# A new order for the opening, own step lists for the last three iterations, and the last batch in halves

**Profiler page.** One profiled execution on the slowest core, in us unless ns is written; L12 is line 12 of the kernel. 1 busy time (PEld: TensorE's weight loads), 2 busy tenths in 40 slices (PEclk: granted clock), 3 DMA queues, 4 the chain that ended last, 5 costly groups with the idle time before them and its releaser, 6 DMA issues.

```text
span 1462.9 us, 35910 instructions
## 1 busy us (share of the span) xinstructions
PE 1352.3 (92%) x12330; PEld 601.3 (41%) x12330; DVE 1195.8 (82%) x2732; ACT 1154.1 (79%) x1252; POOL 734.9 (50%) x1060
## 2 busy tenths in 40 slices
PE   5789999999999999999999999999999999999852
PEld 3334444444444444444444444444444444444331
DVE  6657888889889888988888898888888888988643
ACT  0677888888888888888888888888888888888822
POOL 2324455555455465545545564554556455554333
PEclk9999999999999999999999999999999999999975
DMA  5445564565556556555654555555455456545320
GB/s 180 144 137 163 180 195 153 176 196 149 169 188 195 164 160 196 161 170 175 194 173 156 191 170 167 169 195 186 152 185 182 152 174 193 194 136 179 108 61 30
DMA packets 174541, 241.45 MB, mean 165 GB/s; under 512 B 28320, under 2 KB 145184, under 8 KB 174496
## 3 DMA queue, kind: packets, MB, share of 16 engines
q1 hardware_dynamic: 140160, 206.78, 44.9%
q10 hardware_dynamic: 34336, 34.08, 7.4%
HBM read 154.80 MB, written 69.21 MB: 153 GB/s over the span
## 4 chain that ended last, share of the span: by engine, by line
PE 57%; DVE 17%; POOL 13%; issue 6%; ACT 4%; DMA 1%; SPq 1%; DVEq 0%; POOLq 0%; ACTq 0%
PE heads_ps L644 20%; PE scores_ps L631 12%; PE misc_ps L565 8%; PE misc_ps L533 5%; PE misc_ps L584 4%; POOL y_sb L955 4%; DVE diagonal L1163 3%; PE misc_ps L544 3%; DVE ln_stats L1021 3%; DVE x L1101 3%; POOL q_hl L964 3%; ACT probs L839 2%; PE misc_ps L555 2%; POOL ln_rstd L929 2%; POOL ln_root L929 2%
## 5 line engine op out<-in xcount | busy, mean ns | idle before, releaser
L839 ACT ACTIVATE probs<-scores_ps 128x1024 f32<-128x1024 f32 x768 | 765.5, 1029 | 231.6 <-PE scores_ps L631 231.4
L644 PE MATMUL heads_ps<-probs,v_sb 128*32 128x512 f32 x4096 | 525.5, 603 | 2.3 <-DVE heads L1064 1.8
L1163 DVE TENSOR_TENSOR diagonal<-scores_ps,comp 128x1024 f32<-128x1024 f32 x256 | 311.1, 1215 | 79.8 <-PE scores_ps L631 79.8
L631 PE MATMUL scores_ps<-q_rep,k_rep 64*128 64x128 f16 (+2 forms) x5120 | 329.9, 252 | 30.1 <-ACT probs L839 19.8
L631 PEld LDWEIGHTS scores_ps<-q_rep,k_rep 64*128 64x128 f16 x5120 | 164.6, 94 | 391.1 <-ACT probs L839 196.2
L922 POOL TENSOR_TENSOR ln_neg_mean<-zero,ln_moments 128x4 f32<-128x4 f32 x128 | 38.7, 302 | 421.1 <-DVE ln_moments L1029 421.0
L846 ACT ACTIVATE probs<-diagonal 128x2048 f32<-128x2048 f32 x128 | 246.8, 1928 | 0.0
L964 POOL TENSOR_TENSOR k_hl<-weighted,k_hl 128x768 f16<-128x768 f32 x64 | 105.8, 1653 | 123.9 <-DVE k_hl L1082 123.9
L644 PEld LDWEIGHTS heads_ps<-probs,v_sb 128*32 128x32 f32 x4096 | 91.1, 108 | 168.6 <-issue 164.1
L1075 DVE SCALAR_TENSOR_TENSOR weighted<-misc_ps,edges 128x384 f32<-128x384 f32 x256 | 128.7, 544 | 37.4 <-PE misc_ps L544 30.9
L565 PE MATMUL misc_ps<-wo,heads_c 128*128 128x256 f32 x512 | 129.4, 396 | 7.4 <-POOL heads_c L969 7.4
(11 more groups left out here) (110 smaller groups left out, 1530.3 us busy)
## 6 DMA issues: line engine op xcount, KB each, us to landing
q_rep<-q_scratch SPq DMA_DIRECT2D x128, 384.0 KB, 4.0
k_rep<-k_scratch SPq DMA_DIRECT2D x256, 192.0 KB, 4.4
q_scratch<-q_hl SPq DMA_DIRECT2D x64, 384.0 KB, 2.9
k_scratch<-k_hl SPq DMA_DIRECT2D x64, 384.0 KB, 3.8
x_in<-in_L_attn_x_dram ACTq DMA_DIRECT2D x32, 512.0 KB, 4.1
heads_c<-heads SPq DMA_DIRECT2D x256, 64.0 KB, 2.3
x_res<-in_L_attn_x_dram ACTq DMA_DIRECT2D x32, 512.0 KB, 5.7
den_spread<-den_scratch SPq DMA_DIRECT2D x256, 64.0 KB, 2.3
```

The source lines that it names most:

```text
L631: ins = mm(scores_ps[:, place + par, at:at + n * P], k_rep[rows, pair, kv_, k_cols], q_rep[rows, pair, qv_, q_cols], start=True, stop=True)
L644: ins = mm(heads_ps[W32 * g:W32 * (g + 1), :], v_sb[:, b.slot, kt, at:at + W32], probs[:, quad % 2, g, kt, :], start=(kt == 0), stop=(kt = ...
L839: nc.scalar.activation(flat[:, :, at:at + S], scores_ps[:, place:place + 2, :], ACT.Exp, scale=EXP_SCALE).then_inc(off_probs, 1)
L1163: v.tensor_tensor(diagonal[:, quad % 2, 2 * two:2 * two + 2, :], scores_ps[:, place:place + 2, :], comp[:].rearrange("p t n -> p (t n)").u ...
```

**Timings so far.**

| | before |
|---|---|
| median of 3 runs | 1462.9 us (1462.45 to 1466.45) |
| the profiled execution: time, span | 1464.74 us, 1462.9 us |
| PE (TensorE matmul) busy | 1352.3 us, 92% |
| DVE (VectorE) busy | 1195.8 us, 82% |
| ACT (ScalarE) busy | 1154.1 us, 79% |
| POOL (GpSimd) busy | 734.9 us, 50% |
| mean DMA rate | 165 GB/s |
| chain that ended last, by engine | PE 57%, DVE 17%, POOL 13%, issue 6%, ACT 4% |

**Reference program.**

```python
def attention(x, Wq, Wk, Wv, Wo, W_down_kv, W_up_k, W_up_v):
    q, k, v = x @ Wq, x @ Wk, x @ Wv
    latent_kv = (k + v) @ W_down_kv
    k_rec, v_rec = latent_kv @ W_up_k, latent_kv @ W_up_v
    qh, kh, vh = heads(q), heads(k_rec), heads(v_rec)      # 16 heads of 16
    scores = clip(einsum('bhqd,bhkd->bhqk', qh, kh) * scale, -CLAMP, CLAMP)
    idx = jnp.arange(S, dtype=jnp.float32)
    decay = jnp.exp(-LAMBDA_DECAY * TIME_STEP * jnp.abs(idx[:, None] - idx[None, :]))
    attn = softmax(clip(scores * decay, -CLAMP, CLAMP))
    return einsum('bhqk,bhkd->bhqd', attn, vh) -> (B, S, 256) @ Wo

def ffn(x, weight):
    xh = x @ hadamard(256)
    xq = quantize_activations(xh)        # 4 bits, one scale per token
    wq = ternary(weight)                 # -1, 0, 1 times one scale per output row
    return jnp.einsum('bsi,oi->bso', xq, wq)

# x is (32, 512, 256) float32
x = x + layernorm(attention(layernorm(x)))
x = x + layernorm(ffn(layernorm(x)))
```

**Change tried.** The opening: the load of the feed-forward weight gets a semaphore of its own and is issued once x has landed; the second and third group of loads on SyncE are issued once the first group has landed. On VectorE the ternary weights, the tables of the diagonal blocks and the path choice move up, and the second q weighting moves behind the path choice. TensorE turns the ternary weights before k, and takes the norms before the second q. In the middle, single stages move to other steps of the iteration on TensorE, ScalarE and VectorE, and the lists of GpSimd and of the DMA issues are reordered. The last three iterations are replaced by one list for each engine, with seven PSUM banks in turn; in it the last batch goes from the normalizing of its heads to its store in two halves of two tiles, so each of its stages is issued twice on half of the columns. The parts of the stages that only put `b.rows`, `b.columns`, `b.tiles`, `b.done` or `bank_of(...)` in place of the full range are left out below.

```diff
-    def __init__(self, loop, offset, buffers):
-        self.loop, self.offset, self.buffers = loop, offset, buffers
+    def __init__(self, loop, offset, buffers, half=None, back=None):
+        self.loop, self.offset, self.buffers, self.half, self.back = loop, offset, buffers, half, back
+        self.rows = slice(0, 4) if half is None else slice(2 * half, 2 * half + 2)
+        self.columns = slice(128 * self.rows.start, 128 * self.rows.stop)
+        self.tiles = range(self.rows.start, self.rows.stop)
+        self.last_part = 1 if half is None else half
...
+    def done(self):
+
+        return self.number + 2 if self.half == 1 else self.number + 1
...
-    7: [("pv_end", 3, 3), ("lat", 0, 0)], 9: [("q", 0, 0), ("q", 0, 1)], 11: [("pv", 0, 0)], 13: [("x1T", 0, 0), ("x1T", 1, 0)],
-    15: [("pv", 0, 1), ("k", 0, 0), ("pv", 0, 2), ("k", 1, 0), ("pv", 0, 3)], 17: [("v", 0, 0), ("xh", 0, 0)],
-    19: [("xh", 1, 0), ("pv", 1, 0)], 21: [("pv", 1, 1), ("pv", 1, 2)], 23: [("q", 1, 0), ("q", 1, 1), ("pv", 1, 3)],
-    25: [("y", 0, 0), ("y", 0, 1)], 27: [("qintT", 0, 0), ("pv", 2, 0)], 29: [("y", 1, 0), ("y", 1, 1)],
-    31: [("pv", 2, 1), ("pv", 2, 2), ("pv", 2, 3)],
+    7: [("pv_end", 3, 3), ("lat", 0, 0)], 9: [("q", 0, 0), ("q", 0, 1)], 11: [("pv", 0, 0)],
+    13: [("x1T", 0, 0), ("x1T", 1, 0), ("pv", 0, 1)], 15: [("k", 0, 0), ("pv", 0, 2), ("k", 1, 0), ("pv", 0, 3)],
+    17: [("v", 0, 0), ("xh", 0, 0)], 19: [("xh", 1, 0), ("pv", 1, 0)], 21: [("pv", 1, 1), ("pv", 1, 2)],
+    23: [("q", 1, 0), ("q", 1, 1), ("pv", 1, 3)], 25: [("y", 0, 0), ("y", 0, 1)], 27: [("pv", 2, 0), ("qintT", 0, 0)],
+    29: [("y", 1, 0), ("y", 1, 1)], 31: [("pv", 2, 1), ("pv", 2, 2), ("pv", 2, 3)],
 }
 SCALAR_STEPS = {
-    4: [("load_x", 0)], 6: [("load_res", 0)], 14: [("x1T", 0), ("x1T", 1)], 15: [("z_apply", 0)], 17: [("z_apply", 1)],
-    18: [("z_apply", 2)], 21: [("z_apply", 3)], 22: [("round_x", 0), ("round_x", 1), ("round_x", 2), ("round_x", 3)],
-    28: [("qintT", 0)],
+    6: [("load_x", 0), ("load_res", 0)], 14: [("x1T", 0), ("x1T", 1), ("z_apply", 0)], 18: [("z_apply", 1)],
+    20: [("z_apply", 2), ("z_apply", 3)], 22: [("round_x", 0), ("round_x", 1), ("round_x", 2), ("round_x", 3)], 28: [("qintT", 0)],
 }
 VECTOR_STEPS = {
-    1: [("z", 0), ("z", 1)], 3: [("x1_make",), ("xT", 0)], 4: [("xT", 1), ("x1_stats",)], 7: [("x1_moments",), ("z_stats",)],
-    8: [("heads_end", 3), ("z_moments",), ("lat", 0)], 10: [("q_split", 0)], 13: [("x1_low", 0)],
-    14: [("x1_low", 1), ("k_split", 0), ("den_invert",), ("k_split", 1)], 17: [("v", 0), ("heads", 0), ("act_scales",)], 18: [("v", 1)],
-    21: [("x_stats",)], 23: [("x_moments",), ("quantize",), ("q_split", 1)], 26: [("heads", 1)], 28: [("y", 0)],
-    29: [("y", 1), ("y_stats",), ("y_moments",), ("heads", 2)],
+    0: [("z", 0), ("x1_make",), ("xT", 0)], 1: [("z", 1)], 4: [("xT", 1), ("z_stats",)], 6: [("x1_stats",)], 7: [("x1_moments",)],
+    9: [("heads_end", 3), ("z_moments",)], 10: [("q_split", 0)], 11: [("lat", 0)],
+    15: [("x1_low", 0), ("x1_low", 1), ("k_split", 0), ("den_invert",), ("k_split", 1)], 16: [("v", 0), ("heads", 0), ("act_scales",)],
+    22: [("v", 1), ("x_stats",), ("x_moments",), ("q_split", 1)], 27: [("heads", 1), ("quantize",)],
+    30: [("y", 0), ("y", 1), ("y_stats",), ("y_moments",)], 31: [("heads", 2)],
 }
-POOL_STEPS = ["x1_apply", "rstd4", ("q", 0), ("k", 0), ("k", 1), "add_out", "heads_normalize", "x_apply", "rstd2", ("q", 1)]
-SYNC_STEPS = [("own", "spread", 1), ("a", "gather_den"), ("a", "pack_den"), ("a", "compact", 1), ("a", "return_den"),
-              ("a", "spread_den"), ("pre", "store_k", 0), ("pre", "store_q", 0), ("pre", "spread", 0), ("pre", "store_k", 1),
-              ("c", "store_out"), ("own", "compact", 0), ("pre", "store_q", 1)]
+POOL_STEPS = ["x1_apply", "rstd4", ("q", 0), ("k", 0), ("k", 1), "add_out", "heads_normalize", ("q", 1), "x_apply", "rstd2"]
+SYNC_STEPS = [("own", "spread", 1), ("a", "gather_den"), ("a", "pack_den"), ("a", "compact", 1), ("pre", "store_q", 0),
+              ("a", "return_den"), ("a", "spread_den"), ("c", "store_out"), ("pre", "store_k", 0), ("pre", "spread", 0),
+              ("pre", "store_k", 1), ("own", "compact", 0), ("pre", "store_q", 1)]
+
+TENSOR_CLOSING = [
+    ("pv_end", 1, None, 3, 0), ("pv_end", 1, None, 3, 1), ("pv_end", 1, None, 3, 2), ("pv_end", 1, None, 3, 3), ("z", 3, None, 0, 0),
+    ("z", 3, None, 1, 0), ("x1T", 2, None, 0, 0), ("x1T", 2, None, 1, 0), ("xh", 2, None, 0, 0), ("xh", 2, None, 1, 0),
+    ("y", 1, 0, 0, 0), ("y", 1, 0, 0, 1), ("y", 1, 1, 1, 0), ("y", 1, 1, 1, 1), ("qintT", 2, None, 0, 0), ("z", 2, None, 0, 0),
+    ("z", 2, None, 1, 0), ("x1T", 1, 0, 0, 0), ("x1T", 1, 1, 1, 0), ("xh", 1, 0, 0, 0), ("xh", 1, 1, 1, 0), ("qintT", 1, 0, 0, 0),
+    ("qintT", 1, 1, 0, 0), ("z", 1, 0, 0, 0), ("z", 1, 1, 1, 0),
+]
+SCALAR_CLOSING = [
+    ("x1T", 2, None, 0), ("z_apply", 3, None, 0), ("load_res", 1, None, 0), ("z_apply", 3, None, 1), ("x1T", 2, None, 1),
+    ("z_apply", 3, None, 2), ("z_apply", 3, None, 3), ("round_x", 2, None, 0), ("round_x", 2, None, 1), ("round_x", 2, None, 2),
+    ("round_x", 2, None, 3), ("qintT", 2, None, 0), ("x1T", 1, 0, 0), ("x1T", 1, 1, 1), ("z_apply", 2, None, 0),
+    ("z_apply", 2, None, 1), ("z_apply", 2, None, 2), ("z_apply", 2, None, 3), ("round_x", 1, 0, 0), ("round_x", 1, 0, 1),
+    ("round_x", 1, 1, 2), ("round_x", 1, 1, 3), ("qintT", 1, 0, 0), ("qintT", 1, 1, 0), ("z_apply", 1, 0, 0), ("z_apply", 1, 0, 1),
+    ("z_apply", 1, 1, 2), ("z_apply", 1, 1, 3),
+]
+VECTOR_CLOSING = [
+    ("x1_make", 2, None), ("heads_end", 1, None, 3), ("x1_stats", 2, None), ("z", 3, None, 0), ("x1_moments", 2, None),
+    ("z", 3, None, 1), ("z_stats", 3, None), ("z_moments", 3, None), ("den_invert", 1, None), ("x1_low", 2, None, 0),
+    ("x1_low", 2, None, 1), ("act_scales", 2, None), ("y", 1, None, 0), ("y_stats", 1, 0), ("quantize", 2, None), ("y_moments", 1, 0),
+    ("y", 1, None, 1), ("y_stats", 1, 1), ("y_moments", 1, 1), ("x1_make", 1, 0), ("z", 2, None, 0), ("z", 2, None, 1),
+    ("x1_stats", 1, 0), ("x1_make", 1, 1), ("x1_moments", 1, 0), ("z_stats", 2, None), ("x1_stats", 1, 1), ("x1_moments", 1, 1),
+    ("x1_low", 1, 0, 0), ("z_moments", 2, None), ("x1_low", 1, 1, 1), ("act_scales", 1, 0), ("act_scales", 1, 1), ("quantize", 1, 0),
+    ("quantize", 1, 1), ("z", 1, None, 0), ("z_stats", 1, 0), ("z_moments", 1, 0), ("z", 1, None, 1), ("z_stats", 1, 1),
+    ("z_moments", 1, 1),
+]
+POOL_CLOSING = [
+    ("x1_apply", 2, None), ("rstd4", 3, None), ("heads_normalize", 1, 0), ("heads_normalize", 1, 1), ("add_out", 3, None),
+    ("rstd2", 1, 0), ("rstd2", 1, 1), ("x1_apply", 1, 0), ("x1_apply", 1, 1), ("rstd4", 2, None), ("add_out", 2, None), ("rstd4", 1, 0),
+    ("rstd4", 1, 1), ("add_out", 1, 0), ("add_out", 1, 1),
+]
+SYNC_CLOSING = [
+    ("gather_den", 1, None), ("pack_den", 1, None), ("compact", 1, None, 1), ("return_den", 1, None), ("spread_den", 1, None),
+    ("store_out", 3, None), ("store_out", 2, None), ("store_out", 1, 0), ("store_out", 1, 1),
+]
 
 ORDER_ALL = [step for h in sorted(TENSOR_STEPS) for step in TENSOR_STEPS[h] if step[0] in PARTS]
 
@@ -109,6 +152,24 @@
 
 
 BANK = bank_table()
+
+
+def closing_banks():
+
+    table = {}
+    for stage, back, half, part, _ in TENSOR_CLOSING:
+        key = stage, (half or 0) if stage == "qintT" else part, back
+        if stage in PARTS and key not in table:
+            table[key] = len(table) % CLOSING_BANKS
+    return table
+
+
...
+CLOSING_BANKS = 7
+CLOSING_BANK = closing_banks()
+
+
+def bank_of(stage, part, b):
+    return BANK[stage, part] if b.back is None else CLOSING_BANK[stage, part, b.back]
...
-        FIRST, SECOND, REST = 4, 7, 7
+        FIRST, SECOND, REST = 4, 7, 6
 
 
         first_loaded, second_loaded, rest_loaded, constants = map(sem, ("first_loaded", "second_loaded", "rest_loaded", "constants"))
+        ffn_loaded = sem("ffn_loaded")
...
-            for i in range(B - 2, B + 3):
+            for i in range(B - 2, B):
                 one(i)
+
+        def closing(back, half=None):
+
+            return Batch(0, B - back, 2, half, back)
...
+            sp.wait_ge(first_loaded, 16 * FIRST)
...
-                sp.wait_ge(out_stored, OPEN + 16 * B)
+                for step, back, half, *part in SYNC_CLOSING:
+                    steps[step](closing(back, half), *part)
+                sp.wait_ge(out_stored, OPEN + 16 * (B + 1))
...
-                pe.wait_ge(setup_dve, 4)
+                pe.wait_ge(setup_dve, 3)
...
-                pe.wait_ge(setup_dve, 3)
+                pe.wait_ge(setup_dve, 4)
                 lat_stage(b, 0, 0)
+                turn_ternary()
                 k_stage(b, 0, 0)
                 up_weights(0, w_up_k)
                 up_weights(1, w_up_v)
                 k_stage(b, 1, 0)
-                turn_ternary()
+                weight_norms()
                 for piece in range(2):
                     q_stage(b, 1, piece)
```

(77 more changed lines are left out.)

102 lines of the change are left out of this document (53 added, 49 removed).

**After the run.** New time over old: 0.9849, so faster.

| | before | after |
|---|---|---|
| median | 1463.03 us (1462.45 to 1466.45, 4 runs) | 1441.46 us (1438.49 to 1445.04, 4 runs) |
| ratio, 95% interval | | 0.9849 (0.9821 to 0.9877) |
| the profiled execution: time, span | 1464.74 us, 1462.9 us | 1445.04 us, 1443.2 us |
| first scores start | 41.67 us | 35.92 us |
| last copy of the heads of batch 0, start | 91.16 us | 86.07 us |

The kernel is 1.5% faster. The times in the lower half are starts of the same instruction in both traces, so each difference is the lead of the new kernel at that place: 5.8 us at the first scores, 5.1 us at batch 0, 7.9 us at batch 30, 12.0 us at batch 31, 11.2 us at the normalizing and 19.7 us at the end. The medians lie 21.6 us apart: the profiled execution of the kernel after is the slowest of its four.

What follows compares the result with a forecast made beforehand. TensorE bounds the middle, VectorE's list up to the path choice the opening, one batch's walk between engines the closing. 1462.9 - 7 (opening) - 13 (closing) - 2 (middle) = 1441 us, range 1430 to 1453.

Steps and rivals of the forecast that it cites:

- 7 us from the opening: Opening: 6 us from refilling VectorE's gaps and moving the q weighting, plus 1 us because the first four loads no longer share.
- 13 us from the closing: Closing, no attention left: 11 us from halving the last batch's steps, 2 us from copying the last heads before the statistics.
- 2 us from the middle: Middle: new places of the steps return 0.07 us in each of 28 iterations, 2 us in all, with wide doubt.
- The reading that VectorE's list up to the path choice sets the first scores: Opening: first scores start at 41.67 us, after the path choice at the end of VectorE's list.
- The 2 us from copying the last heads ahead of the statistics: Closing: last heads copied before the statistics, so the denominators leave earlier than at 1400.5 us; 2 us.
- the 11 us for the halves: Closing: large steps, some 32 of 48 us, cost about half, second half one half step behind; 11 us taken.
- The bound from TensorE's busy share: Middle: TensorE busy 38.93 of 40 us at full clock, so new places return at most 1.1 us of every 40.
- The strongest way to the other side: Middle: TensorE waits 0.9 us more in each of 28 iterations for k splits or score banks; 1468 us; slower 0.05.

**Why the prediction was right on the time, and where its steps were not.**

**The cause.** The change made the kernel 21.6 us faster (1463.03 to 1441.46 us, ratio 0.9849 with an interval of 0.9821 to 0.9877), and most of it is idle time at the two ends; some 3 us are gained in the middle. With the closing lists and the last batch in halves alone the kernel took 1454.43 us, 9.4 us less; with the opening alone 1459.0 us, 4.9 us less; with the new tables of the iteration alone 1463.41 us, no clear difference (they pay only beside the new closing). The main part is the halving: with everything changed but the last batch in one piece the kernel took 1450.24 us, 8.8 us more than the whole change.

**The sum.** The forecast was 7 us from the opening, 13 us from the closing, 2 us from the middle: 22 us off, 1441 us. The time came out there, but the terms did not come out as put. In the pair of profiled executions they are 5.1 us up to batch 0, 2.8 us from batch 0 to batch 30, 2.0 us in the last iteration with scores, which belong to no part of the change, and 9.8 us behind it, together the 19.7 us between the two spans. The closing's term was 3.2 us too large and the middle's 0.8 us too small. The opening's 7 us lie between what executions of the same opening gave: 5.1 and 5.9 us at batch 0 where the first q matmuls took 3.75 us, 8.0, 8.9 and 9.7 us where they took 1.95 us. By medians, put in one after another, the closing gave 9.4 us, the opening beside it 7.8 us more and the tables beside both 4.3 us more. That the misses cancel to within half a microsecond is luck.

**The opening, forecast 7 us.** The reading that VectorE's list up to the path choice sets the first scores was right for the kernel before: the list ended 7.6 us earlier (32.87 instead of 40.51 us). The step that failed is that the first scores would follow the choice as closely as before (1.15 us behind it); in the whole change they stood 3.05 us behind it and came only 5.75 us earlier. TensorE waited 2.80 us ahead of v for a bank that the second q weighting, put behind the choice, frees: taken off VectorE's list ahead of the choice, it was still on TensorE's way to the scores. Behind this wait the granted clock was 0.50, and v took 2.08 us instead of 1.13 us. With the opening alone v was as fast as before (1.14 us), but the first scores waited 1.57 us for k to land, so another path took over. And the first q took 3.75 us in the profiled execution of the whole change against 1.95 us before, which no term had in it: in three executions of the same opening where it took 1.95 us the choice ended at 30.3 to 30.5 us and the first scores started at 33.2 to 34.1 us, 7.5 to 8.5 us earlier than before.

**The closing, forecast 11 + 2 us.** The 2 us from copying the last heads ahead of the statistics came as put: before, the copy started 2.05 us behind the last matmul; now it starts 0.07 us behind it. Of the 11 us for the halves the walk gave 8.5 us (48.3 to 39.8 us). The mis-sized part has a name: a VectorE step of 128x2 elements took 2.24 us instead of 0.17 us because GpSimd's residual add of the batch before ran for 2.34 us at that moment. With that add cut to two elements the step took 0.17 us and the walk 37.6 us, 10.7 us less than before, close to the 11. And from the copy of the heads to the normalizing the whole change took 0.8 us longer than before (15.6 instead of 14.8 us), because the last load of the denominators landed after 2.98 us instead of 2.16 us. This goes with the new closing lists: the load took 2.98 to 4.08 us in all five kernels that have them and 2.16 to 2.25 us in the three that don't. The lists also issue the 512 KB load of the residual x within 0.1 us of the first of these loads, where the kernel before issued it 12 us earlier. That this is the reason was not tried.

The rule is on the Trainium skill's page "SBUF — State Buffer", section "Who interferes with whom": VectorE and GpSimd share a pair of ports, a `tensor_scalar` can take it in a two-port mode if its operands meet the conditions, and whichever comes second waits for the whole of the other's instruction. By that rule, the trace agrees: the step began 0.12 us after the add and ended with it.

**The middle, forecast 2 us.** The bound from TensorE's busy share was right in kind: 97% busy leaves little, and the new tables gave 2.5 to 2.8 us from batch 0 to batch 30 in each of the four kernels that had them. The strongest way to the other side, 0.9 us lost in each iteration, did not come. Which of the moved steps brought the gain was not tried; one of them took VectorE's step of 128x1024 elements out of GpSimd's multiply of the heads (0.68 instead of 1.97 us in each batch). What the forecast didn't have is that a term of the middle can be lost behind it: with the tables alone the lead of 4.7 us at batch 31 shrank to 0.9 us at the end. By the trace some 2.4 us of this are the tables' doing in the old closing: the reciprocal for the last batch stands behind a longer chain of the other batch (0.5 us), and a step and a group of statistics of the other batch stand ahead of the last batch's own (1.9 us). The rest is not shown to be theirs: with the opening alone, whose tables and closing are the old ones, 2.3 us were lost between the same copy and the end. The new closing has its own order and keeps the gain: with opening and closing new but the tables old the kernel took 1445.85 us, 4.4 us more than the whole change.

**What does not belong to the change.** The 2.0 us in the last iteration with scores were gained as well (1.8 us) with the closing lists alone, where that iteration's program is the old one. The profiled execution of before had 0.72 of TensorE's clock over 12 us there, the other 1.00. With the opening alone, again with the old program there, it was 0.86, and 1.0 us was gained. What stays open: the three parts alone give 0.42%, 0.09% and 0.63%, in sum 1.14%, against 1.51% together. With the tables at their worth beside the new closing (0.27%) it is 1.32%; the rest is within the intervals of the four ratios and can't be told from chance.

**What to carry to other kernels.**

Where one item walks alone from engine to engine, cutting it in two shortened the walk by 7.6 us of 47, while a new order of the same list gave 0.9 us of it; before counting on half of each step, look for the other items' long GpSimd operations that run beside small VectorE steps on the path. An order of steps that is better in the steady state should not be judged in a kernel whose closing uses the same order, since the closing can give the gain back. And an operation moved behind a gate on one engine's list is off the path only if no other engine waits, ahead of the gate, for the buffer that it frees.

**What the runs showed of the hardware that was not expected.**

The first four q matmuls of the same program took either 1.95 or 3.75 us, at nearly the same moment and with a granted clock of 1.00 in the profile in both cases: 3.75 us in the profiled executions of the opening alone, the tables alone and the whole change, 1.95 or 1.96 us in the four others and in that of the kernel before. It goes with neither opening: the tables alone have the old one. With the new opening the lead at batch 0 was 5.1 and 5.9 us where they took 3.75 us, and 8.0, 8.9 and 9.7 us where they took 1.95 us, so one look at a kernel with a short opening can be off by some 3 us. With the old opening less hangs on it: the lead at batch 0 was -0.2 us where they took 3.75 us and 0.5 us where they took 1.95 us. The matmuls of 3.75 us ran at the lower of the two levels (1.2 and 2.4 GHz): the second q of the kernel before, the same four matmuls at a granted clock of 0.50, took 3.78 us. The 1.00 of the profile is no record there. The trace's first record of the clock, at the full level, begins at 15.6 to 18.0 us in the five executions with 1.95 us and at 20.9 to 23.2 us in the three with 3.75 us, and ahead of it nothing is recorded. TensorE's own work ahead of it does not tell the two apart: in the whole change it was busy from 9.98 to 13.85 and from 14.19 to 16.16 us, with the last batch in one piece from 10.01 to 13.88 and from 14.21 to 16.17 us, and the record begins at 23.2 us in the one and at 16.1 us in the other. What sets the moment stays open.

The Trainium skill's page "TensorE: Matmul & The Clock Gate", section "What's actually happening", says of the slow matmuls at a kernel's start that their number varies from run to run ("And it's run-variable"). The traces agree: it is the same program that shows both.

A VectorE step of 128x2 elements took 2.24 us beside a GpSimd add of 128x1024 elements, in three of the kernels with halves (2.24, 2.24 and 2.23 us), and 0.17 us in the one without that add. It is no matter of this one place. With the last batch in one piece the same step of batch 30, 128x4 elements, met GpSimd's multiply of the heads:

```profile
1400.39 1.98 DVE L1220 TENSOR_SCALAR xscale<-absmax 128x4 f32<-128x4 f32 x1
```

```profile
1400.01 2.34 POOL L1055 TENSOR_TENSOR heads_c<-heads_c,den_spread 128x1024 f32<-128x1024 f32 x1 [6.36 <-DMA den_spread<-den_scratch]
```

It ended 0.03 us behind it. And in the middle of the kernel before, VectorE's step of 128x1024 elements (0.68 us alone) began 0.7 to 1.3 us into GpSimd's multiply in 30 of 32 batches, took 1.66 to 2.24 us and each time ended 0.55 us behind the multiply, whenever it had begun. So a long VectorE step off the path pays as well, and a new order of the steps is a way around it.
